# Top-16 attention: the mask by a second exponential and a subtraction

**Profile.** One profiled execution on the slowest core, in us unless ns is written; L12 is line 12 of the kernel. 1 busy time (PEld: TensorE's weight loads), 2 busy tenths in 40 slices (PEclk: granted clock), 3 DMA queues, 4 the chain that ended last, 5 costly groups with the idle time before them and its releaser, 6 DMA issues. The chain is left out here.

```text
span 12898.9 us, 221391 instructions
## 1 busy us (share of the span) xinstructions
PE 9440.9 (73%) x62287; PEld 7052.5 (55%) x62287; DVE 7584.8 (59%) x19547; ACT 5808.5 (45%) x14503; POOL 5351.6 (41%) x6317
## 2 busy tenths in 40 slices
PE   6666666666666688888888788888878888872673
PEld 3455555555555466666666555555555555672442
DVE  8788888888888433333333577777753333337613
ACT  1454545454545344444444455555543333441521
POOL 3444444444444211111111688888851111110273
PEclk9788888888888788888988999999986666785687
DMA  2000000000000000000000000000000000010133
GB/s 82 3 3 3 3 3 3 3 3 3 3 3 3 9 8 8 8 8 8 8 8 8 2 0 0 0 0 0 0 1 0 0 0 0 27 49 0 24 55 95
DMA packets 122609, 142.67 MB, mean 11 GB/s; under 512 B 17063, under 2 KB 107687, under 8 KB 122407
## 3 DMA queue, kind: packets, MB, share of 16 engines
q1 hardware_dynamic: 89687, 106.23, 2.7%
q0 software_dynamic: 30976, 24.53, 1.4%
q10 hardware_dynamic: 1872, 11.08, 0.2%
HBM read 84.42 MB, written 57.36 MB: 11 GB/s over the span
## 5 line engine op out<-in xcount | busy, mean ns | idle before, releaser
L671 DVE TENSOR_TENSOR_SCAN mam_dB<-mam_dA,mam_dB 128x1360 f32<-128x1360 f32 x512 | 1623.3, 3190 | 29.6 <-DVE mam_dB L660 29.3
L520 PE MATMUL mam_py<-mam_dA,ident 128*128 128x338 f32 x4096 | 1267.6, 454 | 0.0
L590 ACT ACTIVATE mam_dA<-mam_delta,mam_A 128x338 f32<-128x338 f32 x2048 | 1010.4, 569 | 542.0 <-PE mam_py L520 540.8
L437 POOL TENSOR_TENSOR mam_dA<-mam_dB,mam_brow 128x1014 f32<-128x1014 f32 x256 | 552.7, 2159 | 1341.9 <-DVE mam_dB L671 1306.6
L520 PEld LDWEIGHTS mam_py<-mam_dA,ident 128*128 128x128 f32 x4096 | 737.8, 190 | 323.4 <-issue 30.0
L476 PE MATMUL mam_pa<-mam_u_,mam_wdt 128*128 128x169 f32 x1024 | 335.5, 508 | 704.9 <-DVE mam_u_ L628 704.9
L1735 ACT ACTIVATE top_ex<-top_psc,top_nm 128x169 f32<-128x169 f32 (+1 forms) x1408 | 494.8, 398 | 665.6 <-POOL top_nm L1610 665.5
L1617 POOL TENSOR_SCALAR top_left<-top_left 128x338 f32<-128x338 f32 (+1 forms) x768 | 763.8, 995 | 61.4 <-DVE top_left L1824 1.4
L583 ACT ACTIVATE mam_brow<-mam_pb 128x507 f32<-128x507 f32 x512 | 298.9, 584 | 1085.1 <-PE mam_pb L491 1085.1
L1812 DVE MAX8 top_m<-top_psc 128x8 f32<-128x169 f32 (+1 forms) x1408 | 413.0, 331 | 619.2 <-POOL top_ex L1624 603.6
L1651 PE MATMUL top_psc<-top_kk,top_qb 128*128 128x169 f32 (+1 forms) x2816 | 595.8, 332 | 151.4 <-ACT top_ex L1735 149.9
(11 more groups left out here) (487 smaller groups left out, 25792.1 us busy)
## 6 DMA issues: line engine op xcount, KB each, us to landing
tok_xo<-in_xoff SPq DMA_DIRECT2D x64, 196.0 KB, 2.4
moe_table<-gt_rows SPq DMA_DIRECT2D x13, 936.0 KB, 3.7
tok_xb<-in_xbase SPq DMA_DIRECT2D x64, 169.0 KB, 2.3
mamba_out<-mam_mo SPq DMA_DIRECT2D x128, 84.5 KB, 1.8
att_ma<-mamba_out SPq DMA_DIRECT2D x128, 84.5 KB, 1.9
att_mb<-mamba_out SPq DMA_DIRECT2D x128, 84.5 KB, 1.9
moe_acc<-gt_accs SPq DMA_DIRECT2D x13, 832.0 KB, 3.7
ln_x<-moe_acc SPq DMA_DIRECT2D x13, 832.0 KB, 6.4
```

What stands on the lines that cost most here:

```text
L437: nc.gpsimd.tensor_tensor(dA[:, :, n0:n0 + n, 1:LT], dB[:, :, n0:n0 + n, 1:LT], across(brow[:, u, 0:n, :], 1, HALF), ALU.mult).then_inc(ai ...
L520: last = nc.tensor.matmul(py[:, 0:HALF, :], c.ident[:, :], dA[:, :, n_, 1:LT], start=(n_ == 0), stop=(n_ == S - 1))
L590: nc.scalar.activation(dA[:, :, n, 1:LT], delta[:, s], ACT.Exp, scale=A[:, n:n + 1]).then_inc(das["da"], 1)
L671: last = nc.vector.tensor_tensor_scan(flat(dB), flat(dA), flat(dB), 0.0, ALU.mult, ALU.add)
```

**Old kernel.**

| what | value |
|---|---|
| time, median of 3 (lowest to highest) | 12928.18 us (12914.89 to 12934.74) |
| the profiled execution, its time and its span | 12900.66 us, 12898.9 us |
| the mask's instructions (L1617) start, first to last | 7200.9 to 9535.9 us |
| from there, per image (2335.0 / 128) | 18.24 us |
| busy share of the whole span: PE, DVE, ACT, POOL | 73%, 59%, 45%, 41% |
| mean granted TensorE clock, whole span | 0.83 |

**Task.**

```python
def _L0_ffn_ref(x, pos_w, pos_b, qkv_w, qkv_b, wo_w, wo_b):
    N, M, DIM, HEADS, TOPK = (4, 512, 128, 8, 16)
    ...
    qkv = x @ qkv_w.T + qkv_b
    q, k, v = jnp.split(qkv, [c, 2 * c], axis=-1)
    ...
    logits = jnp.einsum('bmd,bpd->bmp', qd * scale, kd)
    _, idx = lax.top_k(logits, TOPK)
    ...
    attn = jax.nn.softmax(jnp.einsum('bmd,bmkd->bmk', q * scale, k_sel), axis=-1)
    out = jnp.einsum('bmk,bmkd->bmd', attn, v_sel)
    ...
    return out @ wo_w.T + wo_b
```

**Patch.** The second pass of VectorE leaves `left` with the scores outside the top 16 unchanged and -3e38 in the top 16. ScalarE now takes exp(left - maximum) in place (`spare`), which is 0 in the top 16 and equals `ex` elsewhere. GpSimd subtracts it from `ex`; its mask instruction is gone. Both transposes of a tile are now of 128 columns (the second holds the last 41 keys and zeros) and go to one PSUM bank, of which there are two, so that one copy of ScalarE takes both halves. That copy is emitted behind the first exponential of two groups later.

```diff
-        left, ex = sb("left", [P, RING, W, NT]), sb("ex", [P, RING, W, NT])
-        lo, hi = sb("lo", [P, 2, ROWS]), sb("hi", [KHI, 2, ROWS])
+        left, ex = sb("left", [P, RING, W, NT]), sb("ex", [P, RING, W, 2 * P])
+        turned = sb("turned", [P, 2, 2, ROWS])
...
-        ptl, pth = ps("ptl", [P, 512]), ps("pth", [P, 512])
+        pt = [ps(f"pt{k}", [P, 2, 256]) for k in range(2)]
...
+                nc.gpsimd.memset(ex[:, :, :, NT:], 0.0)
...
-                def mask(m, n):
-                    rows, w = groups[n][0][1], len(groups[n])
-                    pool.wait_ge(t["left2"], m * len(tiles) + W * n + w)
-                    apart(c, pool)
-                    x = left[0:rows, n % RING, 0:w, :]
-                    nc.gpsimd.tensor_scalar(x, x, BIG, None, ALU.is_equal).then_inc(g["mask"], 1)
-
                 def weigh(m, n):
                     rows, w = groups[n][0][1], len(groups[n])
-                    pool.wait_ge(g["mask"], g.now(m, n))
                     pool.wait_ge(g["exp"], g.now(m, n))
-                    x = ex[0:rows, n % RING, 0:w, :]
-                    nc.gpsimd.tensor_tensor(x, x, left[0:rows, n % RING, 0:w, :], ALU.mult).then_inc(g["norm"], 1)
+                    pool.wait_ge(g["spare"], g.now(m, n))
+                    x = ex[0:rows, n % RING, 0:w, 0:NT]
+                    nc.gpsimd.tensor_tensor(x, x, left[0:rows, n % RING, 0:w, :], ALU.subtract).then_inc(g["norm"], 1)
 
                 order = sorted(((STEP * n + at_, n, f) for n in range(NG) for at_, f in
-                                ((0.8, negate), (3.05, mask), (3.6, weigh))), key=lambda x: x[0])
+                                ((0.8, negate), (4.2, weigh))), key=lambda x: x[0])
...
                 def turn(m, n):
                     pe.wait_ge(g["norm"], g.now(m, n))
-                    pe.wait_ge(g["kept"], g.now(m, n) - 1)
+                    pe.wait_ge(g["kept"], g.now(m, n) - 2)
...
-                        nc.tensor.transpose(ptl[:, a * P:a * P + rows], x[:, 0:P], c.ident[0:rows, 0:rows])
-                        last = nc.tensor.transpose(pth[0:KHI, a * P:a * P + rows], x[:, P:], c.ident[0:rows, 0:rows])
+                        for z in range(2):
+                            last = nc.tensor.transpose(pt[n % 2][:, z, a * P:a * P + rows], x[:, z * P:z * P + P], c.ident[0:rows, 0:rows])
...
+                def spare(m, n):
+                    act.wait_ge(t["left2"], m * len(tiles) + W * n + len(groups[n]))
+                    for a, (r0, rows) in enumerate(groups[n]):
+                        x = left[0:rows, n % RING, a, :]
+                        last = nc.scalar.activation(x, x, ACT.Exp, bias=nm[0:rows, n % RING, a:a + 1])
+                    last.then_inc(g["spare"], 1)
 
                 def keep(m, s, n):
...
-                    nc.scalar.activation(lo[:, s, r0:r0 + rows], ptl[:, 0:rows], ACT.Copy)
-                    nc.scalar.activation(hi[:, s, r0:r0 + rows], pth[0:KHI, 0:rows], ACT.Copy).then_inc(g["kept"], 1)
+                    nc.scalar.activation(turned[:, s, :, r0:r0 + rows], pt[n % 2][:, :, 0:rows], ACT.Copy).then_inc(g["kept"], 1)
                 order = sorted(((STEP * n + at_, n, f) for n in range(NG) for at_, f in
-                                ((1.5, "w"), (5.4, "k"))), key=lambda x: x[0])
+                                ((1.5, "w"), (3.1, "s"), (7.8, "k"))), key=lambda x: x[0])
```

More of the change, by code:

```diff
@@ L1497, in top_attention_stage @@
         r = Round(nc, "top", names, 1)
-        g = Round(nc, "topg", ["score", "neg", "exp", "mask", "norm", "turned", "kept"], NG)
+        g = Round(nc, "topg", ["score", "neg", "exp", "spare", "norm", "turned", "kept"], NG)
         t = Round(nc, "topt", ["first", "left1", "last", "left2"], len(tiles))
@@ L1607, in negate @@
                     pool.wait_ge(t["first"], m * len(tiles) + W * n + w)
-                    pool.wait_ge(g["exp"], g.now(m, n) - RING)
+                    pool.wait_ge(g["spare"], g.now(m, n) - RING)
                     apart(c, pool)
                     nc.gpsimd.tensor_scalar(nm[0:rows, n % RING, 0:w], m8[0:rows, n % RING, 0:w, 0], -1.0, None, ALU.mult).then_inc(g["neg"], 1)
-                def mask(m, n):
-                    rows, w = groups[n][0][1], len(groups[n])
-                    pool.wait_ge(t["left2"], m * len(tiles) + W * n + w)
-                    apart(c, pool)
-                    x = left[0:rows, n % RING, 0:w, :]
-                    nc.gpsimd.tensor_scalar(x, x, BIG, None, ALU.is_equal).then_inc(g["mask"], 1)
                 def weigh(m, n):
                     rows, w = groups[n][0][1], len(groups[n])
-                    pool.wait_ge(g["mask"], g.now(m, n))
                     pool.wait_ge(g["exp"], g.now(m, n))
-                    x = ex[0:rows, n % RING, 0:w, :]
-                    nc.gpsimd.tensor_tensor(x, x, left[0:rows, n % RING, 0:w, :], ALU.mult).then_inc(g["norm"], 1)
+                    pool.wait_ge(g["spare"], g.now(m, n))
+                    x = ex[0:rows, n % RING, 0:w, 0:NT]
+                    nc.gpsimd.tensor_tensor(x, x, left[0:rows, n % RING, 0:w, :], ALU.subtract).then_inc(g["norm"], 1)
                 order = sorted(((STEP * n + at_, n, f) for n in range(NG) for at_, f in
-                                ((0.8, negate), (3.05, mask), (3.6, weigh))), key=lambda x: x[0])
+                                ((0.8, negate), (4.2, weigh))), key=lambda x: x[0])
                 def heads(m, s):
@@ L1639, in finish @@
                             f(m, n)
-                    yield 8.3
+                    yield 10.1
                     pool.wait_ge(r["rz"], m + 1)
@@ L1693, in heads @@
                             scores(m, s, n + 3)
-                        if STEP * n + 4.8 < T:
-                            yield STEP * n + 4.8
+                        if STEP * n + 5.3 < T:
+                            yield STEP * n + 5.3
                             turn(m, n)
@@ L1699, in finish @@
                     for n in range(NG):
-                        if STEP * n + 4.8 >= T:
-                            yield STEP * n + 4.8 - T
+                        if STEP * n + 5.3 >= T:
+                            yield STEP * n + 5.3 - T
                             turn(m, n)
-                    yield 3.4
+                    yield 5.2
                     pe.wait_ge(g["kept"], g.now(m, NG - 1))
@@ L1707, in finish @@
                     for x in range(2):
-                        for keys, v, n in ((lo, vlo, P), (hi, vhi, KHI)):
+                        for z, v, n in ((0, vlo, P), (1, vhi, KHI)):
                             for j in range(4):
@@ L1711, in finish @@
                                 last = nc.tensor.matmul(po[32 * j:32 * j + 32, x, 0:NT], v[0:n, s, 32 * h:32 * h + 32],
-                                                        keys[0:n, s, h * NT:(h + 1) * NT], start=(n == P), stop=(n == KHI))
+                                                        turned[0:n, s, z, h * NT:(h + 1) * NT], start=(n == P), stop=(n == KHI))
                     last.then_inc(r["pv"], 1)
-                    yield 7.2
+                    yield 9.0
                     pe.wait_ge(r["au"], m + 1)
                     nc.tensor.matmul(po[:, :, 0:NT], sel[:, :], au[:, :, :], start=True, stop=True).then_inc(r["zs"], 1)
-                    yield 9.5
+                    yield 11.3
                     pe.wait_ge(r["at"], m + 1)
@@ L1722, in finish @@
                     nc.tensor.matmul(fa[:, 0:NT], cent[:, :], H(m), start=False, stop=True).then_inc(r["xc"], 1)
-                    yield 10.5
+                    yield 12.3
                     pe.wait_ge(r["sq"], m + 1)
@@ L1734, in weights @@
                     for a, (r0, rows) in enumerate(groups[n]):
-                        last = nc.scalar.activation(ex[0:rows, n % RING, a, :], psc[n % RING][0:rows, a * NT:(a + 1) * NT], ACT.Exp,
+                        last = nc.scalar.activation(ex[0:rows, n % RING, a, 0:NT], psc[n % RING][0:rows, a * NT:(a + 1) * NT], ACT.Exp,
                                                     bias=nm[0:rows, n % RING, a:a + 1])
                     last.then_inc(g["exp"], 1)
+                def spare(m, n):
[4 more added lines that the diff above has]
+                    last.then_inc(g["spare"], 1)
                 def keep(m, s, n):
@@ L1751, in step @@
                         weights(m, n)
+                    if f == "s":
+                        spare(m, n)
                     if f == "k":
@@ L1780, in finish @@
                             step(m, s, n, f)
-                    yield 6.6
+                    yield 8.4
                     act.wait_ge(r["pv"], m + 1)
@@ L1784, in finish @@
                     nc.scalar.activation(au[:, :, :], po[:, :, 0:NT], ACT.Copy).then_inc(r["au"], 1)
-                    yield 7.6
+                    yield 9.4
                     act.wait_ge(r["zs"], m + 1)
@@ L1789, in finish @@
```

(4 more changed lines are left out.)

**Estimate beforehand.** VectorE was taken as the floor at 13.2 us per image, with PE's in-order waits leaving some 15.0 us; saving 3.25 x 128 = 415 us gives 12,510 us, range 12,370 to 12,710 us.

**After the run.** Change in run time: +2.2%.

The changed kernel takes 13202.58 us (median of 4; 13183.42 to 13213.23) beside 12921.53 us for the kernel before: 1.0215 times as long, 95% interval 1.0197 to 1.0232. The forecast was 12,510 us with a range up to 12,710. The profiled execution took 13205.72 us, its span is 13203.9 us.

A forecast was written before the change was run, and what follows sets the result against it.

The forecast's parts named there:

- GpSimd sets the pace before, and loses 6 us per image: In this stage GpSimd, busy 16.4 of 18.24 us per image, sets the pace; without the mask about 10.4 us.
- ScalarE comes to about 13 us per image: In this stage ScalarE, at 10.1 us, gains 11 exponentials, about 3.7 us; merged copies give back perhaps 0.8 us.
- VectorE's floor is 13.2 us: VectorE's unhindered image: five groups of 2.20 us, about 1.9 us for the short one, 0.3 us for the last addition.
- PE's waits leave some 15.0 us per image: In this stage PE's in-order waits were expected to leave some 15.0 us per image, saving 415 us in all.
- The stall: Chain through ScalarE's second exponential stalls ScalarE and PE, 1.2 us per group, six groups: 18.6 us/image, 12,970 us; little weight.
- A lower granted clock: Milder risk on PE: a granted clock below 0.99 when PE has less idle time; no size or chance of its own.

**Why the prediction was wrong.**

**The main cause.** The change moved the work of the mask from GpSimd to ScalarE. VectorE fills three buffers (`left`) in turn, and GpSimd's product, now a subtraction, releases them; with the change that release also needs ScalarE's second exponential. ScalarE carries out its list in order, and in it stand the steps of an image's last chain (logarithm and reciprocal, square, root), each waiting for PE or for another engine; GpSimd's product of that chain stood just ahead of a subtraction too. So VectorE stood 3.45 us and 2.91 us in an image for results that ScalarE or GpSimd could have made, had they not been waiting for something else. In all it waited 7.1 us per image, where in the kernel before it had waited 4.8 us for a GpSimd that was busy. An image took 20.46 us in place of 18.24, with no engine busy for more than 72% of the time. With the same instructions and only that chain emitted further apart the kernel took 12,458 us, 0.964 times the kernel before (0.963 to 0.966), and 14.68 us per image. So it is the order, not the amount of work.

**GpSimd sets the pace before, and loses 6 us per image.** Right. It was busy 16.4 us of 18.24 per image and was down to 9.9 (10.4 had been foretold); the subtraction took 0.84 us, a little less than the product's 0.90.

**ScalarE comes to about 13 us per image.** Right: 13.1 us. A second exponential took 0.44 us, a pair 0.76 where 0.69 had been put in, the merged copy 0.59 in place of two of 0.37. The Trainium skill, "ScalarE: Activation LUTs", section "What ACT_TABLE_LOAD costs", gives 280 ns + 0.833 ns per column for an activation whose bias is a pointer operand, which makes an estimate of 421 ns at 169 columns. The trace is near it on either side, 397 ns from PSUM and 439 ns from SBUF, and these measured values are the ones to use.

**VectorE's floor is 13.2 us, and PE's waits leave some 15.0 us per image.** This is the step that failed. It added up what each engine has to do and put the waits in as a small allowance, 1.8 us above VectorE's floor. In the order in which the change was emitted the waits are 7.1 us of VectorE's time per image. With the chain spread out an image took 14.68 us, near the 15.0, but that nearness is in part luck: 15.0 us stood for PE's 14.8 us of work before, 0.4 us more for the change, and its waits, which is over 15.2 us already, and in that run PE was busy for only 12.9 us of an image (350 of 400 us). VectorE's waits there were 1.4 us, and these with its floor of 13.2 us make 14.6.

**The stall was named and given little weight, "since scores are made three groups ahead".** Wrong in the reason. Scores three groups ahead do not help where `left` has three buffers and VectorE needs the subtraction of three groups before. That path had not been followed through ScalarE's list. The form was wrong too: not 1.2 us in each of six groups, but two stalls of about 3 us at the end of each image. Nor does the sum for it come out: six times 1.2 us are 7.2 us, which on the 15.0 us foretold makes 22.2 us and on VectorE's 13.2 us makes 20.4, and neither is the 18.6 us that stood there. That 20.4 is close to the measured 20.46 us is luck, since the stalls lay elsewhere. The other groups of the image in the timeline waited 0.8 us at most.

**A lower granted clock.** Named as a milder risk, and it came, from 0.99 to 0.92 in the same stretch, but the other way round: PE had more idle time, not less. Two images of one trace, with and without the drop, took 20.60 and 19.30 us. What the clock alone costs is not settled: a run with fourteen idle matmuls in PE's longest wait only moved the slow stretch and took 1.0201 times the kernel before, beside 1.0215.

**What is not the cause.** Cutting the second exponential to 8 columns freed 2.4 us of ScalarE per image (busy 210 of 400 us in place of 256) and the kernel took 1.0209 times the kernel before, the same as the change within the intervals. That run alone does not clear the load, since the slow clock also moved in it to the products that make the queries and keys (2.55 us in place of 1.88). But the run that took 12,458 us has all of ScalarE's added work, and its copy out of PSUM is still emitted two groups late.

**How much each wait was worth.** GpSimd's product for the last chain, moved behind the subtraction that had stood right behind it, brought the kernel to 1.0046 (1.0028 to 1.0065). ScalarE's square moved behind the second exponential of the fourth group brought nothing (1.0219), since the first exponential of the fifth group was still behind the square and the root. Both together gave 1.0070. These single moves show that the order matters; that it is the whole of the loss is shown only by the run with all steps moved, which does not tell which of the seven were needed.

**What to carry to other kernels.**

Before work is moved to an engine that has time to spare, list what that engine waits for right ahead of the new place, and who waits for the result. Where the result releases another engine's buffers, each wait in front of it becomes that engine's wait, and how many buffers there are should bound how much is forgiven (here three, for groups of 2.2 us each; the number was not varied). When the moved work is to shorten the loop, the long chains at its end may have to be emitted further apart as well, as here. That this is because the distances that covered them shrink with the loop is argued and not shown.

**What the runs showed of the hardware that was not expected.**

An idle stretch of 2.84 us of PE was followed by half the clock in one image (four transposes 1.11 us, the last products 1.33) and by full clock in another (0.66 and 0.74), in the same trace. Filling that stretch moved the slow one to a place behind waits of 1.08 and 1.26 us, though without the filling waits of 1.08 and 1.25 us there were followed by full clock. With PE busy 88% of a stretch and no long wait the clock stayed at 1.00, while the kernel before had 0.99.

ScalarE and GpSimd both held ready work behind a waiting instruction: the second exponential of the fourth group had its operands, and started only 0.30 us after the square ahead of it, which had waited 3.30 us; the subtraction of the third group stood behind a product that waited 3.72 us. The Trainium skill, "PSUM — Partial Sum Buffer", section "Engine vs sequencer instructions", says that the queues of ScalarE, VectorE and GpSimd are strictly first in, first out; the trace agrees.
